# First silu of a fused attention and FFN kernel: an exponential on ScalarE and three operations on VectorE in place of ScalarE's Silu

### What is the reference?

```python
xn = _layernorm(x, axis=-1)
# attention
qkv = jnp.einsum('bsc,cf->bsf', xn, Wqkv) + bqkv
q, k, v = qkv[:, :, 0], qkv[:, :, 1], qkv[:, :, 2]     # after a reshape to (B, S, 3, 128)
attn = jax.nn.softmax(jnp.einsum('bqd,bkd->bqk', q, k) * scale, axis=-1)
s = jnp.einsum('bqc,cd->bqd', jnp.einsum('bqk,bkd->bqd', attn, v), Wo) + bo
# FFN, weights dequantised
gate_score = jax.nn.silu(jnp.einsum('bsh,ih->bsi', xn, Wg))
intermediate = gate_score * jnp.einsum('bsh,ih->bsi', xn, Wu)
g = _silu(jnp.einsum('bsi,hi->bsh', intermediate, Wd))
x = x + s * g
```

### What was edited?

Silu(x) is x / (1 + exp(-x)). For pair 0 alone ScalarE now writes exp(-g) into `silu32`, and VectorE adds 1, takes the reciprocal and multiplies by g, in place and each waiting for the one before. The one-column exponential `act_warm`, which brings in exp's table, stands two drains earlier, right behind the last store of k. Silu of pairs 1 to 6 is as before, and the first of them is now the first use of silu's table. The semaphore `first_exp_done` is new, and the counts on `silu_done` are one lower.

```diff
@@ ScalarE
+            def first_exp():
+
+                act.wait_ge(s["gu_added"], both_added(1))
+                nc.scalar.activation(silu32[:], g32[:, 0], ACT.Exp, scale=-1.0).then_inc(s["first_exp_done"], 1)
@@ ScalarE, its list
             store_k32(NG - 1)
+            nc.scalar.activation(act_warm[:], ident[:, 0:1], ACT.Exp)
             drain_early(7)
             drain_early(8)
-            silu(0)
-            nc.scalar.activation(act_warm[:], ident[:, 0:1], ACT.Exp)
+            first_exp()
             store_v(NG - 1)
             drain_early(11)
             h_hi(0)
@@ VectorE
+            def first_silu():
+
+                dve.wait_ge(s["first_exp_done"], 1)
+                chain(nc.vector.tensor_scalar(silu32[:], silu32[:], 1.0, None, ALU.add))
+                chain(nc.vector.reciprocal(silu32[:], silu32[:]))
+                chain(nc.vector.tensor_tensor(silu32[:], silu32[:], g32[:, 0], ALU.mult))
+
             def make_h(u):
-                dve.wait_ge(s["silu_done"], u + 1)
+                if u:
+                    dve.wait_ge(s["silu_done"], u)
@@ VectorE, its list
             accumulate_early(9)
             accumulate_early(10)
+            first_silu()
             make_h(0)
             split_v(4)
@@ make_last_h
-                dve.wait_ge(s["silu_done"], u_last + b + 1)
+                dve.wait_ge(s["silu_done"], u_last + b)
```

More of the change, by code:

```diff
@@ L235, in build @@
             attn_product attn_stored last_h_lo_ready dve_small ysum_zeroed ffn_product dve_drained act_drained
-            gu_added y_joined silu_done h_ready h_hi_ready h_lo_ready y_added final_silu final_scaled
+            gu_added y_joined first_exp_done silu_done h_ready h_hi_ready h_lo_ready y_added final_silu final_scaled
             final_ready final_pool_scaled final_pool_ready""".split()
```

### Where does the old version spend its time?

One profiled execution on the slowest core, in us unless ns is written; L12 is line 12 of the kernel. 1 busy time (PEld: TensorE's weight loads), 2 busy tenths in 40 slices (PEclk: granted clock), 3 DMA queues, 4 the chain that ended last, 5 costly groups with the idle time before them and its releaser, 6 DMA issues.

```text
span 120.8 us, 2774 instructions; the slowest of 8 cores (118.7 to 120.8 us)
## 1 busy us (share of the span) xinstructions
PE 96.8 (80%) x964; PEld 79.6 (66%) x964; DVE 88.2 (73%) x221; ACT 81.7 (68%) x170; POOL 72.4 (60%) x82
## 2 busy tenths in 40 slices
PE   6940957497899999999969699996999999986400
PEld 6930955376569679678848598984987777664200
DVE  0036795799798955959847944469889998999890
ACT  3002332839737757546999779998889898969650
POOL 7006469869937806117062001988199999999982
PEclk9998599999999999999999999999999999999995
DMA  1999999999999999996000000000000000000005
GB/s 43 168 290 275 332 311 207 228 237 204 162 179 163 163 173 188 159 166 133 13 0 0 5 0 0 5 0 3 0 0 0 5 3 0 0 0 0 5 3 174
DMA packets 6318, 12.07 MB, mean 100 GB/s; under 512 B 288, under 2 KB 2976, under 8 KB 6176
## 3 DMA queue, kind: packets, MB, share of 16 engines
q0 software_dynamic: 2256, 5.51, 28.9%
q1 hardware_dynamic: 3088, 5.24, 15.4%
q10 hardware_dynamic: 960, 1.14, 3.7%
HBM read 16.87 MB, written 0.52 MB: 144 GB/s over the span
## 4 chain that ended last, share of the span: by engine, by line
PE 36%; ACT 17%; DVE 16%; POOL 11%; issue 11%; DMA 6%; POOLq 1%; DVEq 0%; ACTq 0%
PE bank L1128 15%; PE bank L1036 7%; DMA x_rows<-x 6%; PE bank L1000 5%; PE bank L1063 4%; ACT y_part L532 3%; DVE u L773 3%; DVE bn L697 3%; POOL x_rows L327 3%; DVE xnT L722 2%; POOL x_mul L364 2%; ACT L547 2%; ACT p L609 2%; ACT bank L611 2%; DVE g L773 2%
## 5 line engine op out<-in xcount | busy, mean ns | idle before, releaser
L386 POOL TENSOR_TENSOR ysum<-ysum,y_part 128x1024 f32<-128x1024 f32 (+1 forms) x13 | 27.0, 2079 | 12.2 <-ACT y_part L532 11.2
L773 DVE SCALAR_TENSOR_TENSOR g<-bank,gate_dq,g 128x256 f32<-128x256 f32 x37 | 17.7, 478 | 7.8 <-PE bank L1128 4.6
L1128 PE MATMUL bank<-xnT,gate 128*128 128x256 f16 x112 | 21.3, 272 | 2.0 <-DVE u L773 0.8
L1128 PE MATMUL bank<-xnT,up 128*128 128x256 f16 x112 | 21.4, 272 | 0.0
L532 ACT ACTIVATE y_part<-bank,down_dq 128x256 f32<-128x256 f32 x44 | 18.1, 489 | 2.4 <-PE bank L1128 2.4
L773 DVE SCALAR_TENSOR_TENSOR u<-bank,up_dq,u 128x256 f32<-128x256 f32 x37 | 17.5, 474 | 0.0
L1128 PE MATMUL bank<-h,down 128*128 128x256 f16 x112 | 16.0, 272 | 1.6 <-DVE ysum_apart L757 0.5
L697 DVE BATCH_NORM_STATS2 bn<-x_rows 128x6 f32<-128x512 f32 x16 | 10.1, 680 | 8.0 <-DMA x_rows<-x 8.0
L1000 PE MATMUL bank<-ident,x_rows 128*128 128x128 f32 x64 | 9.6, 295 | 6.8 <-POOL x_rows L327 6.7
L1036 PE MATMUL bank<-xnT,wqkv 128*128 128x256 f16 (+1 forms) x72 | 12.7, 326 | 2.6 <-POOL wqkv L342 1.7
L1128 PEld LDWEIGHTS bank<-xnT,gate 128*128 128x128 f16 x112 | 9.7, 97 | 5.8 <-DVE u L773 2.2
(11 more groups left out here) (125 smaller groups left out, 196.7 us busy)
## 6 DMA issues: line engine op xcount, KB each, us to landing
x_rows<-x SPq DMA_DIRECT2D x3, 1024.0 KB, 18.5
down<-down_q POOLq DMA_DIRECT2D x1, 1792.0 KB, 39.4
gate<-gate_q POOLq DMA_DIRECT2D x1, 1280.0 KB, 22.8
up<-up_q POOLq DMA_DIRECT2D x1, 1280.0 KB, 29.9
x_rows<-x SPq DMA_DIRECT2D x2, 512.0 KB, 9.2
wqkv<-wqkv ACTq DMA_DIRECT2D x1, 768.0 KB, 10.0
x_res<-xT SPq DMA_DIRECT2D x1, 512.0 KB, 26.6
gate<-gate_q POOLq DMA_DIRECT2D x1, 512.0 KB, 13.1
```

Of the source, the lines that this page charges most:

```text
L386: nc.gpsimd.tensor_tensor(ysum[:, js[0]:], ysum[:, js[0]:], y_part[:, tile % Y_RING, js[0]:], ALU.add).then_inc(s["y_added"], 1)
L773: nc.vector.scalar_tensor_tensor(dst, ffn_out(item), scale, dst, ALU.mult, ALU.add).then_inc(s["dve_drained"], 1)
L1128: last = nc.tensor.matmul(ffn_out(item), w, moving, start=(part == 0), stop=(part == 1))
```

### What were the times without the change?

| what | value |
|---|---|
| time, median of 3 runs | 123.04 us |
| the profiled execution, its own time | 122.56 us |
| span of its slowest core | 120.8 us (cores 118.7 to 120.8) |
| PE busy | 96.8 us, 80% |
| DVE busy | 88.2 us, 73% |
| ACT busy | 81.7 us, 68% |
| POOL busy | 72.4 us, 60% |
| chain that ended last | PE 36%, ACT 17%, DVE 16%, POOL 11%, issue 11%, DMA 6% |

### What was expected?

VectorE's list to h(0) was to bound the loop's start: 59.6 + 0.6 + 4.3 + 0.7 + 0.7 = 65.9 us, 66.0 with waits, against 61.70; 4.3 us later, less 0.3 us, gave 127.0 us, between 124.6 and 128.6.

### Faster or slower?

The edit cost 3.5% of the run time.

The changed kernel took 127.47 us, the median of 4 runs (127.31 to 127.64), against 123.22 us for the kernel before in the same rounds: a ratio of 1.0351, 95% interval 1.0318 to 1.0383, or 4.25 us more.

What follows compares the result with a forecast made beforehand.

Steps and rivals of the forecast that it cites:

- VectorE, not ScalarE, would set h(0): Ahead of the softmax loop: ScalarE arrives earlier but needs h(0), which VectorE's longer list delivers at 65.9 us.
- slower is by far the likeliest: Whole kernel's time: chances given were slower 0.86, the same 0.08, faster 0.06.
- The reciprocal's price: VectorE ahead of h(0): 512 columns at about 7.5 ns each on top of a copy's one, 4.3 us.
- The addition: VectorE's operation adding 1 to exp(-g), ahead of h(0): put at 0.6 us.
- the product: VectorE's multiplication by g for silu(0), ahead of h(0): put at 0.7 us.
- The start of the loop: Softmax loop, at h(0)'s float16 part on ScalarE: 66.0 us against 61.70, so 4.3 us later.
- the loop's later steps keep their distances: Softmax loop behind its start: later steps stay equally spaced, so the lateness at its start carries through.
- small waits give 0.3 us back: After the loop's later start: nothing but small waits gives time back, 0.3 us taken off.
- one table load goes and the other moves to where ScalarE waits: ScalarE ahead of the loop: one 1.28 us load removed, the other moved into the 1.20 us wait behind the last k.
- delays two drains by 0.3 us: ScalarE ahead of the loop: the moved table load delays the drains by about 0.3 us.
- The load of silu's table behind the loop: ScalarE behind the softmax loop: this load stands there before and after the change, so it gives nothing back.

### Why the direction and the time were right, and where two terms missed

The main cause of the loss is one instruction on VectorE, the reciprocal over 512 columns. It takes 3.35 us on the path to h(0), for which ScalarE and behind it the softmax loop and TensorE wait. Before the change h(0) was ready at 60.23 us and ScalarE came to it at 61.70 us, so it had 1.5 us to spare. Silu's three operations on VectorE make it 4.6 us later, which leaves 3.1 us of lateness. With the reciprocal alone left out (and silu of pair 0 with it) the kernel took 122.90 us, a ratio of 1.0014 (0.9988 to 1.004) to the kernel before, where the changed kernel stands at 1.0351.

Step by step:

- That VectorE, not ScalarE, would set h(0), and that slower is by far the likeliest. Right: in the changed kernel ScalarE waits 4.15 us for h(0), and the time rose by 4.25 us, from 123.22 to 127.47 us.
- The reciprocal's price, put at 4.3 us. The mechanism was right, the size was off: it measured 3.35 us, 6.3 ns a column and not 8.5. The estimate hung on 15 ns between a reciprocal of two columns (160 ns) and a copy that was itself interpolated. In the profile after, copies of one and of four columns both take 158 ns, so a few ns between such short instructions carry no price per column. They told rightly that a column costs more than a plain operation's 1.3 ns (0.68 us for 512), not how much more.
- The addition, put at 0.6 us, took 0.42 us; the product, put at 0.7 us, took 0.69 us.
- The start of the loop, put 4.3 us later. It was 3.14 us later, by the distance from the last accumulation to the float16 part of h(0), 5.68 us instead of 2.54. The reciprocal and the addition are the difference.
- That the loop's later steps keep their distances. This step failed, as the clock had no term. TensorE stands still for 4.46 us, its granted clock is 0.51 for the next 5.8 us, and from the float16 part of h(0) to the end of the loop it is 18.26 us on the slowest core, where it was 16.67 us. With 80 idle products in that wait, and all else as in the changed kernel, the clock stayed at 1.00, the distance was 16.68 us and the time 125.66 us, a ratio of 1.0238 (1.0182 to 1.0294). So the clock is 1.4 us of the loss by the times, and 1.6 us on the slowest core by the trace.
- That small waits give 0.3 us back. Near in size, but at another place than the loop. At the kernel's end ScalarE waits 0.64 us for VectorE's last sums where it waited 0.99 us, and its last store stands 0.35 us nearer to the loop on every core; the span keeps 0.1 to 0.2 us of it. The kernel with the idle products and the one with the loads put back have the same gain, the two without the reciprocal have less than 0.1 us of it. Why VectorE is earlier there was not tried.
- That one table load goes and the other moves to where ScalarE waits, and delays two drains by 0.3 us. Half right: neither is left, since exp's table was there since the only load ahead, at 1.81 us with the kernel's first Identity. There was no delay. The load of silu's table behind the loop stands in both kernels, as forecast.

So the forecast of 127.0 us came within half a microsecond because two misses cancel: the start of the loop was put 1.2 us too late, and the clock's fall, about 1.5 us, was missing. That they cancel is luck. The direction rests on the reciprocal alone and would have held without the luck.

That the saved loads bring nothing was measured by itself. Put back into the changed kernel they left it at 127.35 us, ratio 1.035 (1.0287 to 1.0412). Put back into the kernel without the reciprocal they gave 123.04 us against 122.90 us. The reason is a tie: with 2.57 us of loads ScalarE's list reaches h(0) 2.70 us behind VectorE's last accumulation, and without them VectorE's own list, an addition and two products, ends at the same 2.70 us. The tie hangs on a collision: without the loads two additions on GpSimd start earlier and fall on the second product, h(0), which takes 1.10 us where it takes 0.69 us with the loads. So about 0.4 us, an estimate from these two, went to the collision.

Two places of the Trainium skill bear on this. Its page "VectorE: DVE Perf Modes", section "First, the fixed hardware budget", calls the reciprocal an iterative divide with a repeat count of 8. Read as 8 cycles a column at the 0.96 GHz of that page's "Specifications", 512 columns would be an estimate of 4.3 us; the trace has 3.35 us, and the measurement decides. The page "TensorE: Matmul & The Clock Gate", section "What's actually happening", has the default state throttled and activity releasing it; the trace agrees, with 0.51 granted behind a wait of 4.46 us and 1.00 when the wait was filled.

### What carries over to other kernels?

Before work moves from one engine to another, price the dearest instruction at its full width: a reciprocal of 512 columns cost 3.35 us here where a product of the same width cost 0.69 us, and it was charged to the one engine that everybody waited for, while the 2.57 us saved on ScalarE brought nothing. When a change makes TensorE wait some microseconds in the midst of its work, add what the lower clock costs behind the wait (here 0.5 to 1.6 us by core), and test it by filling the wait with idle products. Saving time on one of two lists that meet at one point brings nothing once the other list is as long, and what starts earlier for it can collide with the other list: here two additions on GpSimd took 0.4 us from VectorE.

### What did the runs show of the hardware that was not expected?

- VectorE and GpSimd slowed each other in the kernel without the reciprocal. h(0) took 1.10 us on every core where it took 0.69 us in the changed kernel, and the two GpSimd additions under it took longer than the 0.72 us that they took in the changed kernel:

```profile
60.08 0.88 POOL L400 TENSOR_TENSOR g<-g,y_part 128x256 f32<-128x256 f32 x1 [3.42 <-ACT y_part L532]
60.92 1.17 POOL L400 TENSOR_TENSOR u<-u,y_part 128x256 f32<-128x256 f32 x1
```

- VectorE's operations there have two operands in SBUF. Under the reciprocal, which has one, the same two GpSimd additions took 0.72 us each in the changed kernel and the reciprocal 3.35 us on all eight cores. With both loads put back and the reciprocal left out, the additions started only at 62.24 us, behind h(0), and h(0) took 0.69 us. The Trainium skill, page "SBUF — State Buffer", section "SBUF: two separate sides", has VectorE and GpSimd share a port pair, which a VectorE operation with two SBUF inputs holds exclusively against a GpSimd operation that reads SBUF. The trace agrees, as the two slowed each other there and not under the reciprocal. No run here was made for it.
- The cost of the clock's fall differs by core, 0.5 to 1.6 us, in one and the same execution, though all cores run the same list and TensorE waits 4.45 to 4.46 us on each. On the core with the longest span the granted clock was still 0.50 from 71 to 72 us; on the one with the least cost, whose float16 part of h(0) starts at nearly the same time (65.33 and 65.28 us), it was 0.89 from 70 to 71 us and 1.00 behind that. Why a core gets its clock back sooner than another was not tried.
- With the table loads put back and the reciprocal kept TensorE's wait was 3.41 to 3.42 us, and from the float16 part of h(0) to the end of the loop it was 17.10 to 18.22 us by core: as much lost as behind the longer wait. With the reciprocal left out the wait was 1.48 us, the clock stayed at 1.00 and the distance was 16.66 to 16.70 us.
- A table load took 1.28 us and the activation behind it started within 0.02 us of its end (58.08 + 1.28 = 59.36, and 59.37).
